# Two edge convolutions worked by pairs of quads, with VectorE's constants in PSUM

## The edit

Work goes by pairs of quads instead of by batches. VectorE copies gamma, beta and the row of 0 to 127 into a PSUM bank once per convolution and reads them there; the intermediate of the Newton chain lies in the same bank. The chain has 10 links on 64 columns for each pair, instead of 12 links on 128 columns for each batch: its first step is now of third order. ScalarE does the sixteen copies of the pair before, then silu, square, silu, square. TensorE puts one pre-activation behind each sum. The ring `z` has 4 banks instead of 6, `hotT` 4 instead of 6.

```diff
+def quad_at(g):
+
+    i, k = divmod(g, BQ)
+    return Batch(i // RB, i % RB), k
+
+
+def run_pairs(step):
+
+    pairs = [(quad_at(g), quad_at(g + 1)) for g in range(0, NBATCH * BQ, 2)] + [None] * 3
+    for j in range(NBATCH * BQ // 2):
+        step(*pairs[j:j + 4])
+
+
...
-    GQ, PQ = RB * BQ, 6
+    GQ, PQ = RB * BQ, BQ
     WQ = GQ
-    ZQ, SQ, RC = 6, 2, 2 * RB
+    PG = 2 * QT * H0
+    ZQ, SQ, RC = BQ, 2, 2 * RB
...
-        var, tmp = st.sb("var", [P, TB * H0]), st.sb("tmp", [P, TB * H0])
-        rstd = st.sb("rstd", [P, RB, TB * H0])
+        var, ratio = st.sb("var", [P, 2, PG]), st.sb("ratio", [P, PG])
+        rstd = st.sb("rstd", [P, 2, PG])
         u = st.sb("u", [P, 2, QE])
         m = st.sb("m", [P, BQ, QE])
         z = [st.ps(f"z{n}", [P, QE]) for n in range(ZQ)]
         sums = [st.ps(f"sums{n}", [P, QE]) for n in range(SQ)]
+        p_vec = st.ps("p_vec", [P, 512])
+        gammas, betas, iota = (p_vec[:, n * P:(n + 1) * P] for n in range(3))
+        tmp = p_vec[:, 3 * P:3 * P + PG]
 
...
-        NEWTON = 12
+        NEWTON = 10
...
-            def step(b, nxt, after):
-
-                if nxt:
-                    pre_activation(nxt, 1)
-                    pre_activation(nxt, 2)
-                    pre_activation(nxt, 3)
-                sum_up(b, 0)
-                if after:
-                    pre_activation(after, 0)
-                sum_up(b, 1)
-                sum_up(b, 2)
-                sum_up(b, 3)
-            for k in range(BQ):
-                pre_activation(Batch(0, 0), k)
-            pre_activation(Batch(0, 1), 0)
-            run_batches(pe, step)
+            def pair(now, soon, later, _):
+                sum_up(*now[0])
+                if later:
+                    pre_activation(*later[0])
+                sum_up(*now[1])
+                if later:
+                    pre_activation(*later[1])
+            for g in range(BQ):
+                pre_activation(*quad_at(g))
+            run_pairs(pair)
 
...
+            def silu(b, k):
+                done(act, u_ready, b.quad(k) + 1)
+                act.activation(m[:, k, :], u[:, k % 2, :], ACT.Silu).then_inc(m_ready, 1)
...
-            def step(b, nxt, after):
-                starts = starts_of(nc, C, ACT_ENGINE, b)
-                for k in range(BQ):
-                    g = b.quad(k)
-                    done(act, u_ready, g + 1)
-                    act.activation(m[:, k, :], u[:, k % 2, :], ACT.Silu).then_inc(m_ready, 1)
-                    if nxt and k + 1 < BQ:
-                        square(nxt, k + 1)
-                    elif after:
-                        square(after, 0)
-                    if k > 0:
-                        copies(b, k - 1, starts)
-                copies(b, BQ - 1, starts)
             act.wait_ge(cleared, 1)
-            for k in range(BQ):
-                square(Batch(0, 0), k)
-            square(Batch(0, 1), 0)
-            run_batches(act, step)
+            for g in range(2):
+                square(*quad_at(g))
+            starts, before = None, None
+            for j in range(NBATCH * BQ // 2):
+                first, second = quad_at(2 * j), quad_at(2 * j + 1)
+                more = j + 1 < NBATCH * BQ // 2
+                if before:
+                    copies(*before[0], starts)
+                    copies(*before[1], starts)
+                silu(*first)
+                if more:
+                    square(*quad_at(2 * j + 2))
+                silu(*second)
+                if more:
+                    square(*quad_at(2 * j + 3))
+                if first[1] == 0:
+                    starts = starts_of(nc, C, ACT_ENGINE, first[0])
+                before = first, second
+            copies(*before[0], starts)
+            copies(*before[1], starts)
 
...
+            nc.vector.tensor_copy(gammas, gamma).then_inc(constants, 1)
+            nc.vector.tensor_copy(betas, beta).then_inc(constants, 1)
+            nc.vector.tensor_copy(iota, C["iota_row"][:, :]).then_inc(constants, 1)
...
-                        elif n % 3 == 0:
-                            ins = nc.vector.tensor_tensor(tmp[:, :], y, y, ALU.mult)
-                        elif n % 3 == 1:
-                            ins = nc.vector.scalar_tensor_tensor(tmp[:, :], tmp[:, :], -0.5, var[:, :], ALU.mult, ALU.mult)
+                        elif n in (3, 7):
+                            ins = nc.vector.tensor_tensor(tmp, y, y, ALU.mult)
+                        elif n == 4:
+                            ins = nc.vector.tensor_tensor(ratio[:, :], tmp, v, ALU.mult)
+                        elif n == 5:
+                            ins = nc.vector.scalar_tensor_tensor(tmp, ratio[:, :], -10.0 / 3.0, ratio[:, :], ALU.add, ALU.mult)
+                        elif n == 6:
+                            ins = nc.vector.scalar_tensor_tensor(y, tmp, 5.0, y, ALU.add, ALU.mult)
+                        elif n == 8:
+                            ins = nc.vector.scalar_tensor_tensor(tmp, tmp, -0.5 * 0.375 ** 3, v, ALU.mult, ALU.mult)
                         else:
-                            ins = nc.vector.scalar_tensor_tensor(y, tmp[:, :], 1.5, y, ALU.add, ALU.mult)
+                            ins = nc.vector.scalar_tensor_tensor(y, tmp, 1.5 * 0.375, y, ALU.add, ALU.mult)
...
-                nc.vector.tensor_tensor(hot[:, k, :, :], bc(C["iota_row"][:, :].unsqueeze(1), [P, QT, P]),
+                nc.vector.tensor_tensor(hot[:, k, :, :], bc(iota.unsqueeze(1), [P, QT, P]),
...
-                nc.vector.tensor_tensor(ut, ut, bc(gamma.unsqueeze(1), [P, QT, P]), ALU.mult).then_inc(scaled, 1)
+                nc.vector.tensor_tensor(ut, ut, bc(gammas.unsqueeze(1), [P, QT, P]), ALU.mult).then_inc(scaled, 1)
...
-                nc.vector.tensor_tensor(ut, ut, bc(beta.unsqueeze(1), [P, QT, P]), ALU.add).then_inc(u_ready, 1)
-            def step(b, nxt, after):
-
-                for k in range(BQ - 1):
-                    if nxt and k + 2 < BQ:
-                        one_hot_T(nxt, k + 2)
-                    elif after:
-                        one_hot_T(after, 0)
-                    normalize(b, k)
-                    if k + 2 < BQ:
-                        one_hot(b, k + 2)
-                    scale(b, k)
-                    shift(b, k)
-                    if nxt:
-                        variance(nxt, k)
-                k = BQ - 1
-                normalize(b, k)
-                if nxt:
-                    variance(nxt, k)
-                scale(b, k)
-                if nxt:
-                    inverse_std(nxt, 0, 1)
-                shift(b, k)
-                if nxt:
-                    inverse_std(nxt, 1, 2)
-                    if after:
-                        one_hot_T(after, 1)
-                    inverse_std(nxt, 2, 3)
-                    dve.wait_ge(meta_landed[nxt.c], (nxt.q + 1) * META)
-                    one_hot(nxt, 0)
-                    inverse_std(nxt, 3, 4)
-                    one_hot(nxt, 1)
-                    inverse_std(nxt, 4, NEWTON)
-            dve.wait_ge(meta_landed[0], META)
-            one_hot(Batch(0, 0), 0)
-            one_hot(Batch(0, 0), 1)
-            for k in range(BQ):
-                one_hot_T(Batch(0, 0), k)
-            one_hot_T(Batch(0, 1), 0)
-            one_hot_T(Batch(0, 1), 1)
-            for k in range(BQ):
-                variance(Batch(0, 0), k)
-            inverse_std(Batch(0, 0), 0, NEWTON)
-            run_batches(dve, step)
+                nc.vector.tensor_tensor(ut, ut, bc(betas.unsqueeze(1), [P, QT, P]), ALU.add).then_inc(u_ready, 1)
+
+            def pair(now, soon, later, last):
+                normalize(*now[0])
+                normalize(*now[1])
+                scale(*now[0])
+                shift(*now[0])
+                scale(*now[1])
+                shift(*now[1])
+                if last:
+                    one_hot_T(*last[0])
+                if soon:
+                    variance(*soon[0])
+                    one_hot(*soon[0])
+                    variance(*soon[1])
+                    inverse_std(*soon[0], 0, 2)
+                if last:
+                    one_hot_T(*last[1])
+                if soon:
+                    inverse_std(*soon[0], 2, 4)
+                    one_hot(*soon[1])
+                    inverse_std(*soon[0], 4, NEWTON)
+            for g in range(2):
+                one_hot(*quad_at(g))
+            for g in range(BQ):
+                one_hot_T(*quad_at(g))
+            for g in range(2):
+                variance(*quad_at(g))
+            inverse_std(*quad_at(0), 0, NEWTON)
+            for g in range(BQ, BQ + 2):
+                one_hot_T(*quad_at(g))
+            run_pairs(pair)
```

More of the change, by code:

```diff
@@ L503, in conv_edges @@
         zeroed = st.sem("zeroed")
+        constants = st.sem("constants")
         META = 3 * 16
-        NEWTON = 12
+        NEWTON = 10
         block = st.ctx.enter_context(nc.Block())
@@ L545, in pre_activation @@
             def pre_activation(b, k):
```

(61 more changed lines are left out.)

## The computation

```python
def group_norm(x, gamma, beta, num_groups=G, eps=1e-05):
    ...
    var = ((xr - mu) ** 2).mean(-1, keepdims=True)
    xn = (xr - mu) * jax.lax.rsqrt(var + eps)
    return xn.reshape(n, c) * gamma + beta

def mesh_conv(x, src, dst, ea, w1, b1, g, bt, w2, b2):
    m = jnp.concatenate([x[dst], x[src], ea], axis=-1) @ w1 + b1
    m = jax.nn.silu(group_norm(m, g, bt))
    m = m @ w2 + b2
    n = x.shape[0]
    out = jax.ops.segment_sum(m, dst, num_segments=n)
    cnt = jax.ops.segment_sum(jnp.ones((dst.shape[0],), m.dtype), dst, num_segments=n)
    return out / jnp.clip(cnt, 1.0)[:, None]
```

## The kernel as it stood

| | us |
|---|---|
| median of 3 runs | 9479.17 (9474.84 to 9484.22) |
| profiled execution, its own time | 9485.96 |
| its span in the trace | 9484.3 |
| TensorE busy | 7248.4 (76%) |
| VectorE busy | 6653.2 (70%) |
| GpSimd busy | 6545.8 (69%) |
| ScalarE busy | 4194.0 (44%) |

### Its profile

The page is one execution under the profiler, slowest core; times in us unless marked ns, Lnnn a source line. Parts: engine busy times, 40 slices in busy tenths (PEclk is TensorE's granted clock), DMA queues, the critical chain, the costliest instruction groups (busy, mean ns, idle before and its releaser), DMA issues. The chain is left out here.

```text
span 9484.3 us, 177103 instructions
## 1 busy us (share of the span) xinstructions
PE 7248.4 (76%) x44314; PEld 5824.4 (61%) x44314; DVE 6653.2 (70%) x13926; ACT 4194.0 (44%) x19386; POOL 6545.8 (69%) x6618
## 2 busy tenths in 40 slices
PE   2777777777577777777657777777746999999994
PEld 2555555555455555555546666666635999999993
DVE  5778777777677778878776666666665555555556
ACT  0455555555355555555413333333322555555552
POOL 5777777777377777777537777777704777777770
PEclk7999999999798999999879888898866999999996
DMA  5444444443344444444356666666624666666663
GB/s 138 132 126 126 126 126 126 127 127 108 88 128 126 127 127 128 126 126 126 87 163 193 192 192 190 191 194 192 190 72 107 146 145 145 145 145 146 145 146 90
DMA packets 1667933, 1322.98 MB, mean 139 GB/s; under 512 B 578730, under 2 KB 1444339, under 8 KB 1666782
## 3 DMA queue, kind: packets, MB, share of 16 engines
q1 hardware_dynamic: 1427212, 770.46, 29.6%
q0 software_dynamic: 237088, 539.87, 21.9%
q10 hardware_dynamic: 2610, 1.32, 0.1%
HBM read 1250.67 MB, written 60.09 MB: 138 GB/s over the span
## 5 line engine op out<-in xcount | busy, mean ns | idle before, releaser
L533 POOL DMA_INDIRECT conv_gath<-b,plan x3232 | 3336.0, 1032 | 1148.7 <-issue 979.9
L900 POOL DMA_INDIRECT gat_gath<-g,idx x1616 | 1541.0, 954 | 738.6 <-issue 491.8
L900 POOL DMA_INDIRECT attn_gath<-kv,plan x1616 | 1542.1, 954 | 677.2 <-issue 482.7
L605 ACT ACTIVATE acc<-conv_sums,acc 128x1 f32 x3232 | 847.2, 262 | 1727.3 <-PE conv_sums L567 1359.7
L558 PE MATMUL conv_z<-conv_gath,ident 128*128 128x512 f32 x1616 | 917.1, 651 | 632.5 <-DMA conv_gath<-b,plan 631.3
L567 PEld LDWEIGHTS conv_sums<-conv_hot,conv_m 128*128 128x128 f32 x6464 | 956.2, 224 | 621.2 <-ACT conv_m L614 403.8
L567 PE MATMUL conv_sums<-conv_hot,conv_m 128*128 128x128 f32 x6464 | 1005.1, 313 | 359.8 <-ACT conv_m L614 359.8
L555 PEld LDWEIGHTS conv_z<-conv_win,conv_hotT 128*128 128x128 f32 x6464 | 925.1, 206 | 457.2 <-issue 457.2
L650 DVE TENSOR_REDUCE conv_var<-conv_sq 128x32 f32<-128x512 f32 x808 | 549.6, 680 | 775.1 <-ACT conv_sq L597 775.0
L1029 ACT COPY small<-attn_smalls 40x127 f32 x1616 | 417.6, 258 | 1311.5 <-PE attn_smalls L973 1273.2
L551 PE MATMUL conv_z<-conv_wblock,conv_ea 128*128 128x512 f32 x1616 | 938.8, 666 | 34.2 <-DVE conv_hotT L643 33.3
(11 more groups left out here) (361 smaller groups left out, 15443.7 us busy)
## 6 DMA issues: line engine op xcount, KB each, us to landing
conv_win<-a SPq DMA_DIRECT2D x3232, 64.0 KB
conv_places<-places SPq DMA_DIRECT2D x202, 512.0 KB
attn_win<-q SPq DMA_DIRECT2D x1616, 64.0 KB
plan<-in_xeT SPq DMA_DIRECT2D x404, 256.0 KB
conv_gath<-b,plan POOLq DMA_INDIRECT x3232
attn_places<-places SPq DMA_DIRECT2D x101, 512.0 KB
plan<-places SPq DMA_DIRECT2D x404, 128.0 KB
attn_gath<-kv,plan POOLq DMA_INDIRECT x1616
```

Of the source, the lines that this page charges most:

```text
L533: pool.indirect_dma_start(gath[:, b.c * BQ + k, t, :], None, b_table, bass.IndirectOffsetOnAxis(ap=C["src"][:, b.quad(k) * QT + t:b.quad(k ...
L605: act.activation(acc[:, bass.ds(n0, 1)], sums[so][:, t * P:t * P + 1], ACT.Identity, bias=acc[:, bass.ds(n0, 1)]).then_inc(placed, 1)
L900: pool.indirect_dma_start(gath[:, b.c * BQ + k, t, :], None, table, bass.IndirectOffsetOnAxis(ap=rows, axis=0))\
```

## Timing with the edit

Run time went down by 2.6%.

The changed kernel took 9235.58 us (median of 4 runs, 9233.29 to 9237.82) where the kernel before, beside it, took 9477.58 us: a ratio of 0.9744 (95% interval 0.9727 to 0.9761), or 242 us less.

A forecast was written before the change was run, and what follows sets the result against it. GpSimd's gathers were taken to bound the convolutions: about 80 ns saved on each of 3232 gathers, 260 us, less 15 us for stalls between pairs, leaves about 9235 us, range 9180 to 9380.

The forecast's parts named there:

- GpSimd sets the pace: In the convolutions GpSimd's gathers bound the time: 1.33 us a gather, 21.3 us a batch of 16, expected 20.0 after.
- Two SBUF operands hold a gather: VectorE instructions with two SBUF operands hold off a gather's start; without them it falls to about 0.95 us.
- A gather of 1.97 us in the timeline of before, read as held by two one-hot builds in a row: A gather starting under a one-hot build with both operands in SBUF, followed by another, lasts 1.97 us instead of 0.94.
- Afterwards only short links with two SBUF operands were expected to hold gathers: With one-hot build, scale, shift and most Newton links using PSUM, only short two-SBUF-operand links remain; gather about 0.95 us.
- VectorE has room for two chains a batch: VectorE's Newton chain grows from 12 to 20 links, 3.9 to 5.2 us; near 19 us a batch, under GpSimd's 20.0.
- 15 us for stalls between pairs: Little VectorE time is left for stalls between the pairs, so 15 us was taken off the gain.
- The sum: Whole-kernel forecast: 260 us gained on gathers, less 15 us for stalls, leaving about 9235 us.
- the 260: Expected gain in us on the gathers: about 80 ns on each of 3232.
- The way to the other side: Four banks and two Newton chains make VectorE wait for ScalarE every pair: 22 us a batch, 9620 us; slower, chance 0.09.

## Review

### Why the prediction was right, and where it missed

The main cause of the gain is that GpSimd's gathers are no longer held off by VectorE instructions that read two operands from SBUF. It shows in the gathers' mean, 1032 ns before and 960 ns after on 3232 gathers: 232.0 us of the 248.2 us by which the span fell in the two profiled executions. It shows too in the run that put the constants back into SBUF and left all else as changed: gathers of 1048 ns and 9520.27 us, slower than the kernel before. The other way round, the old order with scale and shift reading from PSUM, and nothing else changed, took 9295.46 us.

- **GpSimd sets the pace: right.** Before and after, the gathers follow each other with issue time alone between them (113.4 of 114.3 us of idle time before, 121.0 of 121.0 after, in 500 us). Where this no longer held, short gathers gave nothing: the old order with a ring of five banks instead of six took 9645.01 us with the constants in PSUM and gathers of 964 ns, and 9651.67 us with the constants in SBUF and gathers of 1039 ns.
- **Two SBUF operands hold a gather: right for most gathers, but not for every one.** The gathers that started under one-hot build, scale and shift took 265.2 us above 940 ns each before, and 4.5 us after. A held gather ended about 0.82 us after VectorE's instruction. But 198 gathers that started in the first 30 ns of a scale were not held; there the scale took 742 ns instead of 680. The Trainium skill, "SBUF — State Buffer", section "Who interferes with whom", says that a VectorE instruction with two SBUF inputs contends with a GpSimd instruction that reads SBUF. Its section "Summary: rules for kernel authors" says that the second one to issue fully blocks until the first finishes. The trace agrees for the held gathers. For the 198 the measurement decides otherwise: they started second and were not held, and the scale lost about 60 ns. The section "Who interferes with whom" also infers that tensor_tensor leaves the making of DMA descriptors alone. For these indirect DMAs the measurement decides otherwise, as they are held all the same: under the one-hot build of before they took 352 ns longer on average. Which part of a gather is held is not shown.
- **A gather of 1.97 us in the timeline of before, read as held by two one-hot builds in a row: right in part.** It ended 0.83 us after the Newton link behind the second build, so four instructions in a row held it: a build, a Newton link, a build and this link, which has two SBUF operands as well. Twenty gathers under a one-hot build of before were held in this way. The line of that last link, in the kernel before:

```profile
1520.18 0.28 DVE L674 SCALAR_TENSOR_TENSOR conv_tmp<-conv_tmp,conv_var 128x128 f32<-128x128 f32 x1
```

- **Afterwards only short links with two SBUF operands were expected to hold gathers: this step failed.** In the changed kernel the Newton links hold almost nothing (under 4 us for all of them). What remained was the build of the transposed one-hot, a tensor_scalar with a single SBUF tensor: 44.6 us on gathers that started under it, and 8.5 us on gathers that started shortly before it, under the variance. The prediction expected 950 ns a gather and 260 us; it was 960 ns and 232 us. With that build reading a PSUM operand the gather took 944 ns and the kernel 9189.53 us.
- **VectorE has room for two chains a batch: right.** About 19 us a batch was estimated. It is busy 454.0 of 500 us, in which 24.8 batches pass: 18.3 us each. The 64-column links take 202 to 241 ns, 220 was estimated.
- **15 us for stalls between pairs: not needed.** In the steady stretch no gather waited for anything but issue, and GpSimd's whole wait for TensorE is 1.5 us.
- **The sum: its closeness is luck.** 9235 us was forecast and 9235.58 measured, but misses cancel in it. The gathers gave 28 us less than the 260. On the other side no stalls came (15 us), and the convolutions ended sooner after their last gather, 19.7 and 20.2 us instead of 29.9 and 31.7, which no term of the prediction held; about 5 us of this were lost outside the convolutions.
- **The way to the other side** (a ring of four and waits for squares in every pair) did not come: VectorE's wait for squares fell from 89.7 to 23.5 us in 500. The danger was real in the other order: with one bank less, five instead of six, the old order went from 21.3 to 22.2 us a batch.

What the order by pairs is for can be read from these runs: by itself it gives nothing, but it lives with four banks, which frees the bank for the constants, where the old order can't spare one.

### What to carry to other kernels

Where GpSimd issues indirect DMAs back to back, look at the longest of them in the timeline and at what VectorE ran when each started. An operand moved to PSUM can be worth more than a shorter instruction. Before paying for it with a PSUM bank, find out which loop that bank feeds: the engine that sets the pace must still be the same one afterwards. Expect holds to shift as the beat of the two engines shifts, so sum them by instruction again after each change.

### What the hardware showed that was not expected

A tensor_scalar from SBUF to SBUF with one input tensor holds gathers as well: 317 started under it in the changed kernel, 308 of them took over 40 ns more than 940. It handles 512 columns in 489 ns where a tensor_tensor takes 678. The Trainium skill, "VectorE: DVE Perf Modes", section "Mode 2×_2P — use both read ports for one tensor", says that in the mode of that name an instruction with one tensor, from SBUF to SBUF, as a tensor_scalar can be, reads it through both read ports. The shorter time and the holds agree with it. A tensor_reduce from SBUF to SBUF with one input, 680 ns long, held none: 242 gathers started with over 163 ns of it to come in the kernel before, with a median excess of 4 ns.

This tensor_scalar also meets a gather that started before it. In the changed kernel 135 gathers began 350 to 450 ns ahead of it and ended 119 ns after it (median). None of the 17 that began 550 to 600 ns ahead was held, but the tensor_scalar then took 601 to 643 ns instead of 481. A tensor_tensor with two SBUF operands did neither: in the run that normalized, scaled and shifted in place, 357 one-hot builds began 450 to 500 ns after a gather's start, and neither side was delayed: the builds took 676 ns and the gathers 944 ns (medians).

The square of the Newton iterate reads one SBUF tensor twice, and that counts as two operands. With its output in SBUF (the kernel before) 27 of 37 gathers under it were delayed by over 40 ns. With its output in PSUM (the changed kernel) 140 gathers started under it with over 163 ns of it to come, and none was delayed. These started in its first 23 ns, and the square then took 270 ns instead of 233 (medians), so VectorE was the one that waited. That the moment decides and not the output's place shows in the old order with the constants in PSUM and a ring of five: its square writes to PSUM too, and 10 gathers that started 71 to 81 ns after it were delayed by 78 to 91 ns, while 4 in its first 4 ns were not.
